# Ranking network on one core: second halves of the pair dots placed by identity matmuls instead of DMA, dots in two steps, new orders of work

## Chip, cores and metric

The kernel runs on one core of a Trainium2 chip. The metric is the device time in microseconds (us), the median of repeated runs. All times below are us unless marked ns. PE is the tensor engine, PEld its weight loads, DVE the vector engine, ACT the scalar engine, POOL the engine that issues the row gathers, SP the engine that issues the other DMAs.

## What is computed

For 1024 samples: a bottom network (13 → 512 → 256 → 128), 26 embedding rows of 128 values per sample fetched from 26 tables, the dot product of every pair of the 27 vectors (351 values), and a top network (480 → 1024 → 1024 → 512 → 256 → 1).

```
x = numerical_input
for w, b in bot_params: x = relu(x @ w.T + b)
emb = vmap(lambda tbl, idx: tbl[idx])(emb_tables, categorical_inputs.T)
concat = concatenate([x[:, None, :], transpose(emb, (1, 0, 2))], axis=1)
inter = einsum('bnd,bmd->bnm', concat, concat)
y = concatenate([x, inter[:, ti, tj], pad], axis=1)     # ti, tj: below the diagonal
for w, b in top_params[:-1]: y = relu(y @ w.T + b)
return y @ w.T + b
```

## The kernel before

The 1024 samples are 8 tiles of 128. A tile has two halves of 64 samples. Everything is unrolled, and each engine runs its own list of steps, written out by hand as a string of letters (`PE_PLAN`, `ACT_PLAN`, `DVE_PLAN`); engines meet only at semaphores. An engine runs its list strictly in this order, so a step that waits holds back all that stand behind it.

**Gathers.** POOL issues 208 indirect DMAs (line 364), 13 for each half of a tile, each bringing 128 rows into one of 16 ring slots of `gathered`. They follow one another without pause; the row numbers come first from four DVE operations on all 208 columns (lines 791 to 798).

**Turns (T).** PE transposes what has landed into PSUM (`turned`, line 400), in groups of 4, 3, 3 and 3 gathers per half; ACT and DVE copy each group into `vT` (line 541).

**Dots (d).** One step for each half: 64 products of 26 by 26 (one per sample), each in one of four 32-column strips of the array, into the PSUM tile `dots` (line 414). The trace shows every f32 matmul that is not a transpose as two records, so a step has 128.

**Pairs.** ACT and DVE copy the dots out. Four blocks per strip already stand in their right rows and go to `pairs` (line 552). The others go to `dots_j` (line 547) and from there by six small DMAs to their rows of `pairs` (lines 298, 303, 305), issued by SP, for three halves in part by ACT (`SPLIT_MOVES`).

**Split (s).** The top network works on each number as a high and a low part: ACT rounds (`xs`, lines 624 and 630), DVE subtracts (750, 753). Each product takes three matmuls: high by high, high by low, low by high.

**Top network (m, f, u, q, y).** Layers 1 and 2 for a tile: pieces m of 3 matmuls of 512 columns for each 128-row chunk (line 444). A block's result goes through DVE (`wide`, lines 765 and 769), is transposed back (f, line 457), and rounded and subtracted (642, 777). Layers 3 and 4 (u, line 474; q, line 492) and the last one (y, line 501) take two tiles at a time. Piece m of layer 1 with p = 1 of a tile needs all pairs of that tile.

**Start.** PE also computes the bottom network (b, line 389) in 28 blocks. The top weights arrive in 17 loads and are split into parts by ACT and DVE until about 63 us. Step z (line 508) is five matmuls whose result nobody reads.

The order around the end of the gathers, in letters: `f T mmm T m f d mmmmmm f mmm ff m m f ...`. The last T is the last turn of tile 7, the d behind it the dots of its second half.

Of the kernel before, what the change touches and what calls it, by code (L numbers as in the profile page):

```python
# [25 lines left out]
TURNS = (4, 3, 3, 3)  # L26
# [3 lines left out]
RING = 16  # L30
LANDINGS = 8
# [7 lines left out]
ONES_ROW = 95  # L39
PAD_ROW = 127  # L40
MOVES = 6

# [49 lines left out]
SPLIT_MOVES = ((0, 1), (1, 1), (7, 1))  # L92
# [5 lines left out]
GROUPS = ((0,1),(2,3),(4,5),(6,7))  # L98
GROUP_OF = [(g, group.index(t)) for t in range(TILES) for g, group in enumerate(GROUPS) if t in group]
GROUP_N = P * max(len(group) for group in GROUPS)  # L100
# [3 lines left out]
BLOCKS = [(0, 0), (0, 512), (1, 0), (1, 512)]  # L104
NW = len(BLOCKS)
WIDE = 512
BLOCK_PIECES = [[(0, 1), (1, 4)], [(0, 1), (1, 4)], [(0, 2), (2, 4), (4, 6), (6, 8)], [(0, 2), (2, 4), (4, 6), (6, 8)]]
LATER_PIECES = [(2, 0), (2, 1), (3, 0), (3, 1), (2, 2), (2, 3), (3, 2), (3, 3)]


def first_pieces(t):

    if t > 0 and GROUP_OF[t][1] == 0:
        return [(0, 0), (0, 1), (1, 0), (1, 1)]
    return [(0, 0), (1, 0), (0, 1), (1, 1)]


PIECES = [(t, i, p) for t in range(TILES) for i, p in first_pieces(t) + LATER_PIECES]

LOW_OF_PIECE = {(2, 0): 0, (3, 0): 0, (2, 2): 1}  # L120
# [6 lines left out]
END_PIECES = [(0, 0, 2), (0, 2, 4), (1, 0, 4)]  # L127
# [9 lines left out]
    bbbbbbbbbbbTbbTbbTTdbbbbTbbTbbbTbTdTbbbTmzTmmTfmfmmTdTmmmTTdmmmTmmfTfmmffTTmmmmTmmmmTfTdfTuuduTu  # L137
    TuuuuqTTqqmymdfmmTmfTTmTmdmmmmmmfmTmTTffmmmTfTmmmmmfmTdufTuTudTuuuTuTTqudqqmmyTfmmmTfTmTmdmmTmmm
# [3 lines left out]
    rrhwhwwhrwwhwwhrwbbwhrvwwhwhvwwshereeewwrwhvhrwwhrvwwbwheeMeerwsvwbhhvHsHeveeebveeMeebsHvHsHHvvH  # L142
    evHeeebbVeeVveeUUVUVUsvRRyeHeeesbHvveeeebsHvHHsvHHveeHeebvVbeeVeeUUvVUvsVUeReReebyHsvHveeeebsvHH
    vsHeHeeebvvHeHeeebVVvsUUVUvVUeReeRevyHsvHeeMeesHHHHHHVVUUVUVURRy
"""
DVE_PLAN = """
    rrlrlrlllrrllrvlrlrlrvllhllereereslvrrllhrlvrlllleereervlsllvlcllocsloveeeeveeceecvsooccsovovccv
    oeeeeoveeeeuuuuvsceeoecvesoveeeeccsovcvoocsvococeeeoveeveeeuuvusueeeecvocsvoeeeevccsvococsoevoee
    ecvcoeeoeevsuuvuueveeecvocsoeeeecscocoocococouuuu
# [8 lines left out]
BLOCK_LIST = [(t, i) for t in range(TILES) for i in range(NW)]  # L158
UNIT_LIST = [(g, m) for g in range(len(GROUPS)) for m in range(UNITS)]
# [3 lines left out]
def build(nc, xT, idx, tables, bw0, bw1, bw2, w0, w1, w2, w3, vecs, biases, last_bias, out):  # L163
    with ExitStack() as ctx:
# [19 lines left out]
        dots_j = sb("dots_j", [SMALL, SMALL, HALF], F32)  # L184
# [51 lines left out]
        pairs_set = sem("pairs_set")  # L236
        pairs_in = [sem(f"pairs_in{h}") for h in range(2)]
# [6 lines left out]
        lo_done = sem("lo_done")  # L244
        units_half = sem("units_half")
# [45 lines left out]

        def unit_in_bank(m, g):

            return acc[:, m % 2, 0:P * len(GROUPS[g])]

        def move_rows(queue, t, h, r):
            at, j = 32 * r + big_rows(r), small_first(r) - 1
            queue.dma_start(pairs[at:at + small_rows(r), t % 2, h].rearrange("p c b -> p (c b)"),
                            dots_j[0:small_rows(r), j:j + 3].rearrange("p j b -> p (j b)")
                            ).then_inc(pairs_in[h], 16)  # L300

        def move_first(queue, t, h):
# [7 lines left out]
        def _(sp):  # L310
# [21 lines left out]
            for t, h in HALVES:  # L332
                sp.wait_ge(small_act, 2 * t + h + 1)
# [11 lines left out]
        def _(pool):  # L345
# [24 lines left out]
        def _(pe):  # L370
# [33 lines left out]
            def dot(t, h):  # L404
                pe.wait_ge(vT_dve, 4 * t + 2 * h + 2)
                pe.wait_ge(vT_act, 4 * t + 2 * h + 2)
                pe.wait_ge(vT_bottom, 2 * t + h + 1)
                if t > 0:
                    pe.wait_ge(big_act, 2 * t + h - 1)
                    pe.wait_ge(big_dve, 2 * t + h - 1)  # L410
                for a in range(QROWS):
# [5 lines left out]
                last.then_inc(dots_done, 1)  # L417

            def piece(t, i, p):
                n, m = BLOCKS[i]  # L420
                if p == 0 and i >= 2:
                    pe.wait_ge(wide_copied, NW * t + i - 1)
                elif p == 0 and t == 0 and i == 0:
                    pe.wait_ge(*bottom_read(len(BOT_ORDER) - 1))
                    pe.wait_ge(*bottom_read(len(BOT_ORDER) - 2))
                elif p == 0 and t > 0:
                    g = GROUP_OF[t - 1][0]
                    if GROUP_OF[t][0] == g:
                        pe.wait_ge(wide_copied, NW * t + i - 1)
# [442 lines left out]
```

## Time and profile before

| | us |
|---|---|
| median of 3 runs (lowest, highest) | 322.01 (321.35, 322.18) |
| the profiled execution | 321.56 |
| its span, first to last instruction | 319.8 |
| PE busy | 302.2 (94% of the span) |
| POOL busy | 199.9 |
| DVE busy | 146.8 |
| ACT busy | 129.4 |

The profile is of one execution. The difference between its time and its span, 321.56 − 319.8 = 1.8, is start and end around the instructions. A busy time counts an instruction until its result is out, so busy instructions on PE overlap; where the pace matters it is read from start to start.

### The profile page before, as it was taken

The page shows a single profiled execution, that of the slowest core. Times are in us where ns is not written, and L with a number is a line of the kernel's source. Part 1 is how long each engine was busy: PE and PEld are TensorE (multiplying, and loading weights), DVE is VectorE, ACT ScalarE, POOL GpSimd, SP SyncE. Part 2 cuts the span into 40 slices and gives each one's busy share as a digit, 9 for nine tenths or more (in the row PEclk, how much of TensorE's full clock was granted, in tenths as well). Part 3 has the DMA queues.
Part 4 walks back from the last instruction along what each step waited for, and adds up shares of the span by engine and source line. Part 5 has one row for each costly group of instructions (what it writes and reads, how often), then busy time and mean ns, then how long its engine had stood idle before and what let it go on. Part 6 is the DMA issues. An engine that isn't in the chain of part 4 may idle for free.

```text
span 319.8 us, 8784 instructions
## 1 busy us (share of the span) xinstructions
PE 302.2 (94%) x3600; PEld 252.7 (79%) x3600; DVE 146.8 (46%) x344; ACT 129.4 (40%) x351; POOL 199.9 (63%) x216
## 2 busy tenths in 40 slices
PE   8996999898999799989999999999999999999996
PEld 5674667687788699768888899888889988878895
DVE  4575877844533342624525355244625352541301
ACT  2998496233311454323214455233414542320122
POOL 5777777777777777777777777777777772000000
PEclk9998799999999999999999999999999999999999
DMA  6999622222222222223222223232222221000000
GB/s 200 367 391 369 191 51 61 44 62 57 56 52 55 60 57 52 61 54 60 51 51 58 61 57 61 53 59 52 58 56 57 53 63 27 6 0 2 1 0 3
DMA packets 13852, 24.99 MB, mean 78 GB/s; under 512 B 5754, under 2 KB 7770, under 8 KB 13812
## 3 DMA queue, kind: packets, MB, share of 16 engines
q0 software_dynamic: 6656, 13.64, 19.9%
q1 hardware_dynamic: 6934, 10.76, 9.6%
q8 instruction: 29, 0.48, 0.6%
q14 instruction: 11, 0.09, 0.1%
q10 hardware_dynamic: 222, 0.01, 0.0%
HBM read 23.92 MB, written 0.00 MB: 75 GB/s over the span
## 4 chain that ended last, share of the span: by engine, by line
PE 77%; DMA 8%; issue 4%; DVE 3%; SPq 3%; ACT 2%; POOL 2%; ACTq 0%; DVEq 0%; POOLq 0%
PE acc L444 41%; PE acc L474 12%; PE dots L414 6%; PE turned L400 6%; DMA w_raw<-w 6%; PE flipped L457 4%; PE acc L492 3%; PE acc L389 3%; DMA gathered<-tables,rows_of 2%; SPq L323 2%; POOL gathered L364 2%; PE acc L501 1%; DVE w_lo L738 1%; PE acc L508 1%; DVE wide L765 1%
## 5 line engine op out<-in xcount | busy, mean ns | idle before, releaser
L364 POOL DMA_INDIRECT gathered<-tables,rows_of x208 | 198.4, 954 | 65.3 <-issue 58.2
L444 PE MATMUL acc<-w_hi,s_h 128*128 128x512 f32 x256 | 85.9, 400 | 0.0
L444 PEld LDWEIGHTS acc<-w_hi,s_h 128*128 128x128 f32 x256 | 48.1, 188 | 9.8
L444 PE MATMUL acc<-w_lo,s_h 128*128 128x512 f32 x128 | 50.0, 391 | 0.0
L474 PE MATMUL acc<-s_h,w_hi 128*128 128x256 f32 x256 | 48.9, 285 | 0.1
L444 PE MATMUL acc<-w_hi,xs 128*128 128x512 f32 x128 | 44.8, 405 | 0.4 <-ACT bottom L584 0.4
L474 PEld LDWEIGHTS acc<-s_h,w_hi 128*128 128x128 f32 x256 | 40.3, 189 | 0.9 <-issue 0.5
L642 ACT ACTIVATE s_h<-flipped 128x512 fp32r<-128x512 f32 x32 | 19.0, 598 | 42.2 <-PE flipped L457 41.8
L474 PE MATMUL acc<-s_h,w_lo 128*128 128x256 f32 x128 | 35.7, 279 | 0.0
L400 PE MATMUL turned<-ident,gathered 128*128 128x128 f32 x208 | 32.4, 276 | 3.1 <-DMA gathered<-tables,rows_of 3.1
L414 PE MATMUL dots<-vT 128*26 128x26 f32 x2048 | 28.3, 192 | 5.9 <-issue 2.8
L541 ACT COPY vT<-turned 128x384 f32<-128x384 f32 x32 | 16.5, 516 | 41.1 <-PE turned L400 40.7
L414 PEld LDWEIGHTS dots<-vT 128*26 128x26 f32 x2048 | 23.1, 103 | 12.6 <-issue 10.2
L541 DVE COPY vT<-turned 128x512 f32<-128x512 f32 (+1 forms) x32 | 19.9, 622 | 26.2 <-PE turned L400 26.1
L400 PEld LDWEIGHTS turned<-ident,gathered 128*128 128x128 f32 x208 | 24.6, 141 | 8.6 <-DMA gathered<-tables,rows_of 4.1
L777 DVE SCALAR_TENSOR_TENSOR s_h<-flipped,s_h 128x512 fp32r<-128x512 f32 x32 | 22.0, 689 | 18.0 <-ACT s_h L642 17.4
L444 PEld LDWEIGHTS acc<-w_hi,xs 128*128 128x128 f32 x128 | 24.1, 188 | 5.2 <-ACT bottom L584 0.7
L444 PEld LDWEIGHTS acc<-w_lo,s_h 128*128 128x128 f32 x128 | 24.1, 188 | 4.6
L552 DVE COPY pairs<-dots 26x48 f32<-26x48 f32 (+3 forms) x128 | 26.6, 208 | 2.2
L552 ACT COPY pairs<-dots 26x48 f32<-26x48 f32 (+3 forms) x128 | 23.9, 187 | 7.5 <-issue 6.0
L769 DVE TENSOR_TENSOR wide<-acc,bias 128x512 f32<-128x512 f32 x16 | 11.1, 691 | 32.7 <-PE acc L444 32.4
L389 PE MATMUL acc<-hb,bw_sb 128*128 128x256 f32 x80 | 24.4, 455 | 1.6 <-DVE hb L719 1.0
(56 smaller groups left out, 334.9 us busy)
## 6 DMA issues: line engine op xcount, KB each, us to landing
w_raw<-w SPq DMA_DIRECT2D x17, 512.0 KB, 13.7
gathered<-tables,rows_of POOLq DMA_INDIRECT x208
bw_sb<-bw SPq DMA_DIRECT2D x1, 512.0 KB, 3.8
bias<-biases SPq DMA_DIRECT2D x1, 512.0 KB
pairs<-dots_j SPq DMA_DIRECT2D x16, 10.5 KB
pairs<-dots_j SPq DMA_DIRECT2D x16, 8.2 KB
pairs<-dots_j SPq DMA_DIRECT2D x16, 6.0 KB
pairs<-dots_j SPq DMA_DIRECT2D x13, 3.8 KB
```

The costliest lines, as they stand in the source:

```text
L364: nc.gpsimd.indirect_dma_start(gathered[:, c % RING, :], None, tables, bass.IndirectOffsetOnAxis(ap=rows_of[:, c:c + 1], axis=0)).then_inc ...
L389: last = nc.tensor.matmul(acc[:, j % 2, 0:BOT_N], lhsT, rhs, start=(k == 0), stop=(k == len(terms) - 1))
L400: last = nc.tensor.transpose(turned[:, G % 2, e * P:(e + 1) * P], gathered[:, (first_fetch(G) + e) % RING, :], ident[:])
L414: last = nc.tensor.matmul(dots[32 * q:32 * q + TABLES, h, a * TABLES:(a + 1) * TABLES], vT[:, s, 0:TABLES], vT[:, s, 1:SLOT], start=True, ...
L444: last = nc.tensor.matmul(acc[:, i % 2, :], h[:, k, part, :], w[:, at:at + WIDE], start=(k == 0 and f == 0), stop=(k == KCH[n] - 1 and f = ...
L457: last = nc.tensor.transpose(flipped[:, i % 2, c * P:(c + 1) * P], wide[:, i % 2, c * P:(c + 1) * P], ident[:])
L474: last = nc.tensor.matmul(unit_in_bank(m, g), w[:, at:at + P], s_h2[:, k, part, 0:n], start=(k == 0 and f == 0), stop=(k == KCH[2] - 1 and ...
L541: return engine_copy(vT[:, HALF * h:HALF * (h + 1), slot:slot + 2 * n], turned[:, G % 2, 0:n * P].rearrange("p (m s) -> p s m", s=HALF))
L552: return engine_copy(pairs[32 * r:32 * r + rows, t % 2, h, :, b:b + QROWS], src[:, j:j + 3, :])
L642: nc.scalar.activation(out, flipped[:, i % 2, :].rearrange("p (c b) -> p c b", b=P), ACT.Relu).then_inc(hi_done, 1)
L769: nc.vector.tensor_tensor(dst, src, bias[:, m:m + WIDE], ALU.add).then_inc(wide_copied, 1)
L777: nc.vector.scalar_tensor_tensor(part[:, :, 1, at], flipped[:, i % 2, :].rearrange("p (c b) -> p c b", b=P), 0.0, part[:, :, 0, at].bitcas ...
```

## The change

1. For the second half of every tile (`PLACED`, all 8) the six DMAs are gone. `dots_j` now stands at partitions 32 to 45 of a 128-partition tile whose other rows are zero, and PE brings the values to their rows: seven matmuls (step S) with slices of the identity as weights, each in one 32-column strip, then one full matmul (step P) that adds the rows which stand right already. The result is in PSUM bank 0 of `dots`.
2. The split of the pairs falls into two (first half from `pairs`, second half from `dots`), so a tile has three split steps.
3. The dots of a half are two steps of 32 products.
4. Turns are of 4, 4, 4 and 1 gathers.
5. The row numbers of tile 0's first half are computed ahead of the others, so that POOL can begin.
6. DVE clears `pairs` for the placed halves (step z of its list), and clears `dots_j` once.
7. The pieces q are four, of two chunks each, alternating between the two outputs.
8. SP issues all remaining moves; step z of PE is not in the list any more.
9. All three lists are new.

The parts for groups of one tile (`alone`) are not used with these `GROUPS`.

```diff
-TURNS = (4, 3, 3, 3)
+TURNS = (4, 4, 4, 1)
+INDEX_PARTS = (slice(0, 2 * COLS), slice(2 * COLS, 2 * COLS * TILES))
+MOVED_FROM = 32
+PLACED = (0, 1, 2, 3, 4, 5, 6, 7)
-SPLIT_MOVES = ((0, 1), (1, 1), (7, 1))
+SPLIT_MOVES = ()
-END_PIECES = [(0, 0, 2), (0, 2, 4), (1, 0, 4)]
+END_PIECES = [(0, 0, 2), (1, 0, 2), (0, 2, 4), (1, 2, 4)]
...
-    TTmfmmfTmfdTfmmmmmTmmTTmfdfuuTuuTuuuTTuqdTqqmmTyfTmmmTmfdmmmmmmfmmmffmmfmmmmmmfmufuuuuuuuqqqy
+    mPmfmffmmmmfmmmmmfmufuuuuuuuqqqqy
...
             for t, h in HALVES:
+                if placed(t, h):
+                    continue
...
-            pool.wait_ge(idx_steps, 4)
+                    if c in (INDEX_PARTS[0].start, INDEX_PARTS[1].start):
+                        pool.wait_ge(idx_steps, 4 if c == 0 else 8)
...
-                for a in range(QROWS):
+                for a in range(QROWS // 2 * part, QROWS // 2 * (part + 1)):
...
+            def place_moved(t):
+                def put(r, row, rows, cols, j, first):
+                    part = dots[32 * r:32 * r + rows, 0, cols]
+                    k = (cols.stop - cols.start) // HALF
+                    nc.tensor.matmul(part, ident[:, MOVED_FROM - row:MOVED_FROM - row + rows],
+                                     dots_j[:, j:j + k].rearrange("p j b -> p (j b)"), start=first, stop=False,
+                                     tile_position=(0, 32 * r))
+                pe.wait_ge(small_act, 2 * t + 2)
+                pe.wait_ge(small_dve, 2 * t + 2)
+                pe.wait_ge(moved_zero, 1)
+                pe.wait_ge(big_act, 2 * t + 1)
+                pe.wait_ge(big_dve, 2 * t + 1)
+                every = slice(0, 3 * HALF)
+                put(0, 31, 32, every, 0, True)
+                put(1, -32, 32, every, 0, True)
+                put(2, big_rows(2), 32, every, small_first(2) - 1, True)
+                put(3, big_rows(3), 32, every, small_first(3) - 1, True)
+                put(0, big_rows(0), 31, every, small_first(0) - 1, False)
+                put(1, 30, 32, slice(0, 2 * HALF), 0, False)
+                put(1, big_rows(1), 31, every, small_first(1) - 1, False)
+            def place_own(t):
+                pe.wait_ge(big_act, 2 * t + 2)
+                pe.wait_ge(big_dve, 2 * t + 2)
+                nc.tensor.matmul(dots[:, 0, 0:3 * HALF], ident[:], pairs[:, t % 2, 1].rearrange("p c b -> p (c b)"),
+                                 start=False, stop=True).then_inc(placed_done, 1)
...
+                elif part == 2:
+                    act.wait_ge(placed_done, sum(k <= t for k in PLACED))
+                    dst, src = xs[:, 1:4, 0, HALF:P], dots[:, 0, 0:3 * HALF].rearrange("p (c b) -> p c b", c=3)
```

**Place 1, PE, around the last turn.** Before: second-layer pieces of tile 6 (`acc<-w_hi,s_h`), the last turn of tile 7 (three transposes), one more such piece, a transpose back and the dots of the last half in one step.

```order
L444 MATMUL acc<-w_lo,s_h 128x512
L444 MATMUL acc<-w_hi,s_h 128x512 x2
L444 MATMUL acc<-w_lo,s_h 128x512
L444 MATMUL acc<-w_hi,s_h 128x512
L400 MATMUL turned<-ident,gathered 128x128 x3
L444 MATMUL acc<-w_hi,s_h 128x512
L444 MATMUL acc<-w_lo,s_h 128x512
L444 MATMUL acc<-w_hi,s_h 128x512 x2
L444 MATMUL acc<-w_lo,s_h 128x512
L444 MATMUL acc<-w_hi,s_h 128x512
L457 MATMUL flipped<-ident,wide 128x128 x4
L414 MATMUL dots<-vT 26x26 x64
```

Now, from the turn before the last one (four transposes) on:

```order
L481 MATMUL turned<-ident,gathered 128x128 x4
L574 MATMUL flipped<-ident,wide 128x128 x4
L481 MATMUL turned<-ident,gathered 128x128
L527 MATMUL acc<-w_hi,xs 128x512
L527 MATMUL acc<-w_lo,xs 128x512
L527 MATMUL acc<-w_hi,xs 128x512 x2
L527 MATMUL acc<-w_lo,xs 128x512
L527 MATMUL acc<-w_hi,xs 128x512 x2
L527 MATMUL acc<-w_lo,xs 128x512
L527 MATMUL acc<-w_hi,xs 128x512
L527 MATMUL acc<-w_hi,s_h 128x512
L527 MATMUL acc<-w_lo,s_h 128x512
```

The last turn has one transpose, and it has moved ahead of two pieces: nine matmuls of layer 1 of tile 6 (its second block, `xs`) and six of its layer 2 (`s_h`; the rest of them stands behind the excerpt, then the first of the two dot steps). Before, these 15 stood ahead of the last turn. The rest behind the last turn is what stood there before, in nearly the same order, with the two dot steps apart and the steps of place 2 added.

**Place 2, PE, the new steps of tile 7.** The last rows of the last layer-2 piece of tile 6, then S, a layer-1 piece of tile 7 that needs only the bottom network's output, P, and the next such piece.

```order
L527 MATMUL acc<-w_hi,s_h 128x512
L539 MATMUL dots<-dots_j,ident 32x192 x4
L539 MATMUL dots<-dots_j,ident 31x192
L539 MATMUL dots<-dots_j,ident 32x128
L539 MATMUL dots<-dots_j,ident 31x192
L527 MATMUL acc<-w_hi,xs 128x512
L527 MATMUL acc<-w_lo,xs 128x512
L527 MATMUL acc<-w_hi,xs 128x512
L561 MATMUL dots<-pairs,ident 128x192
L527 MATMUL acc<-w_hi,xs 128x512
L527 MATMUL acc<-w_lo,xs 128x512
```

Before, nothing stood in place of the rows of lines 539 and 561.

**Place 3, DVE, start.** Before:

```order
L789 MEMSET bottom 128x256
L791 TENSOR_SCALAR idx_wrap<-idx_raw 128x208
L793 ISA idx_wrap<-idx_raw,idx_wrap 128x416
L795 TENSOR_SCALAR idx_raw<-idx_wrap 128x208
L798 ISA rows_of<-rows_of,idx_raw 128x416
L799 MEMSET pairs 128x768
```

Now:

```order
L959 MEMSET bottom 128x256
L960 MEMSET dots_j 128x896
L963 TENSOR_SCALAR idx_wrap<-idx_raw 128x26
L966 ISA idx_wrap<-idx_raw,idx_wrap 128x52
L969 TENSOR_SCALAR idx_raw<-idx_wrap 128x26
L973 ISA rows_of<-rows_of,idx_raw 128x52
L963 TENSOR_SCALAR idx_wrap<-idx_raw 128x182
L966 ISA idx_wrap<-idx_raw,idx_wrap 128x364
```

POOL's first gather waits for the fourth of these operations in either kernel; they now work on an eighth of the columns.

## Rows read from the trace of the kernel before

**Rows 1.** The page: busy time of the engines, share of the span, instructions

```profile
PE 302.2 (94%) x3600; PEld 252.7 (79%) x3600; DVE 146.8 (46%) x344; ACT 129.4 (40%) x351; POOL 199.9 (63%) x216
```

**Rows 2.** Who waited for whom: us in total, times, longest

```profile
PE turned L400 <- DMA gathered<-tables,rows_of: 3.1, 3, 1.6
...
ACT xs L630 <- DMA pairs<-dots_j: 10.3, 4, 4.7
```

**Rows 3.** Timeline of POOL: start, us, engine, line, operation, tiles, count, idle before

```profile
4.59 1.11 POOL L364 DMA_INDIRECT gathered<-tables,rows_of  x1 [2.25 <-DVE rows_of L798]
...
230.21 0.94 POOL L364 DMA_INDIRECT gathered<-tables,rows_of  x1 [0.30 <-issue]
...
261.43 0.94 POOL L364 DMA_INDIRECT gathered<-tables,rows_of  x1 [0.30 <-issue]
...
265.17 0.94 POOL L364 DMA_INDIRECT gathered<-tables,rows_of  x1 [0.30 <-issue]
```

**Rows 4.** Chain that ended last, around the last turns: start, us, what

```profile
253.94 3.16 DMA gathered<-tables,rows_of
...
264.26 0.55 PE turned L400 x3
264.81 4.14 PE acc L444 x18
```

**Rows 5.** Timeline of PE behind the last turn: steps f, d and m, and f with m behind it

```profile
269.03 0.48 PE L444 MATMUL acc<-w_hi,s_h 128*128 128x512 f32 x1
...
270.51 0.60 PE L457 MATMUL flipped<-ident,wide 128*128 128x128 f32 x4
271.04 1.27 PE L414 MATMUL dots<-vT 128*26 128x26 f32 x128
272.23 0.50 PE L444 MATMUL acc<-w_hi,s_h 128*128 128x512 f32 x1
272.57 0.40 PE L444 MATMUL acc<-w_lo,s_h 128*128 128x512 f32 x1
...
280.60 0.60 PE L457 MATMUL flipped<-ident,wide 128*128 128x128 f32 x4
280.95 0.48 PE L444 MATMUL acc<-w_hi,xs 128*128 128x512 f32 x1
```

**Rows 6.** Timeline of DVE at the start

```profile
2.92 0.27 DVE L791 TENSOR_SCALAR idx_wrap<-idx_raw 128x208 int32<-128x208 int32 x1 [1.78 <-DMA idx_raw<-idx]
3.93 0.38 DVE L798 CUSTOM_DVE_ANT_0 rows_of<-rows_of,idx_raw 128x416 uint16<-128x416 uint16 x1
```

**Rows 7.** Stretches of the dots (line 414 alone): PE busy, PEld busy, granted clock, DMA

```profile
206.89:207.49 0.60, 0.60 (x72) 0.60 (x74) 1.00 0.55 109
...
208.09:208.69 0.60, 0.52 (x35) 0.31 (x23) 1.00 0.53 109
271.04:271.64 0.60, 0.60 (x72) 0.60 (x74) 1.00 0.00 0
271.64:272.24 0.60, 0.60 (x79) 0.56 (x66) 1.00 0.00 0
```

**Rows 8.** Timeline of PE: the dot step that began at 139.56, and its idle time

```profile
142.45 0.40 PE L414 MATMUL dots<-vT 128*26 128x26 f32 x28 [1.51 <-issue]
```

**Rows 9.** The page's groups: busy us, mean ns of one, idle before

```profile
L414 PE MATMUL dots<-vT 128*26 128x26 f32 x2048 | 28.3, 192 | 5.9 <-issue 2.8
L552 DVE COPY pairs<-dots 26x48 f32<-26x48 f32 (+3 forms) x128 | 26.6, 208 | 2.2
```

**Rows 10.** Timeline of PE: step z, then a turn; and the idle time near the end

```profile
52.50 2.32 PE L508 MATMUL acc<-bottom 128*128 128x256 f32 x10
54.66 0.49 PE L400 MATMUL turned<-ident,gathered 128*128 128x128 f32 x3
...
313.23 0.28 PE L492 MATMUL acc<-s_h,w_hi 128*128 128x256 f32 x1
313.97 0.39 PE L492 MATMUL acc<-s_h,w_hi 128*128 128x256 f32 x1 [0.46 <-DVE s_h L785]
```

More of the change, by code:

```diff
@@ L38, with placed, moves_of, parts_in @@
 SMALL = 14
-ONES_ROW = 95
-PAD_ROW = 127
+ONES_ROW = 127
+LAST_ROWS = slice(96, 128)
+PAD = (1, 127)
+MOVED_FROM = 32
 MOVES = 6
+PLACED = (0, 1, 2, 3, 4, 5, 6, 7)
+def placed(t, h):
+    return t in PLACED and h == 1
+def moves_of(t, h):
+    return MOVES * sum(not placed(k, h) for k in range(t + 1))
+SPLITS = [(t, part) for t in range(TILES) for part in range(3 if t in PLACED else 2)]
+SPLIT_NO = {part: k for k, part in enumerate(SPLITS)}
+def parts_in(t):
+    return SPLIT_NO[t, 2 if t in PLACED else 1] + 1
 def big_first(r):
@@ L108, with alone @@
[L108 to L120, printed above, removed]
+PAIR_GROUPS = [g for g, group in enumerate(GROUPS) if len(group) == 2]
+GROUP_N = 2 * P
+def alone(t):
+    return len(GROUPS[GROUP_OF[t][0]]) == 1
@@ new lines @@
+BLOCKS = [(0, 0, 512), (0, 512, 512), (1, 0, 512), (1, 512, 512), (2, 0, 256), (2, 256, 256), (3, 0, 256)]
+LAST_BLOCK = len(BLOCKS) - 1
+BLOCK_PIECES = [[(0, 1), (1, 4)], [(0, 1), (1, 4)], [(0, 2), (2, 4), (4, 6), (6, 8)], [(0, 2), (2, 4), (4, 6), (6, 8)],
+                [(0, 4), (4, 8)], [(0, 4), (4, 8)], [(0, 2), (2, 4)]]
+BLOCK_LIST = [(t, i) for t in range(TILES) for i in range(len(BLOCKS) if alone(t) else 4)]
+BLOCK_NO = {block: k for k, block in enumerate(BLOCK_LIST)}
+HIDDEN_LIST = [(t, i) for t, i in BLOCK_LIST if i < LAST_BLOCK]
@@ new lines, with earlier, piece_order @@
+HIDDEN_NO = {block: k for k, block in enumerate(HIDDEN_LIST)}
+def earlier(t, i):
+    if i >= 2:
+        return t, i - 2
+    if t == 0:
+        return None
+    return t - 1, ((6, 5) if alone(t - 1) else (2, 3))[i]
+def piece_order():
+    order = []
+    for t in range(TILES):
+        g, u = GROUP_OF[t]
+        if t > 0 and alone(t - 1):
+            order += [(t, 0, 1), (t, 1, 1)]
+        elif t > 0 and u == 0:
+            order += [(t, 0, 0), (t, 0, 1), (t, 1, 0), (t, 1, 1)]
+        else:
+            order += [(t, 0, 0), (t, 1, 0), (t, 0, 1), (t, 1, 1)]
+        order += [(t, i, p) for i, p in [(2, 0), (2, 1), (3, 0), (3, 1), (2, 2), (2, 3), (3, 2), (3, 3)]]
+        if alone(t):
+            order += [(t, 4, 0), (t, 5, 0), (t, 4, 1), (t, 5, 1), (t, 6, 0)]
+            order += [(t + 1, 1, 0)] if t + 1 < TILES else []
+            order += [(t, 6, 1)]
+            order += [(t + 1, 0, 0)] if t + 1 < TILES else []
+    return order
@@ L533, in _ @@
                     keep_warm()
+                if step == "S":
+                    place_moved(next(moved))
+                if step == "P":
+                    place_own(next(own))
                 if step == "y":
@@ L826, in _ @@
                     unit_low(*next(units))
+                if step == "z":
+                    clear_pairs(next(clears))
 def kernel(**inputs):
```

299 lines of the change are left out of this document (183 added, 116 removed).

## Prediction

> **What bounds the kernel now.** I began with the busy times [rows 1]: PE 302.2 of a span of 319.8. That says PE-bound, and any matmul added to it looks like lost time. But a share is an average, so the waits came next [rows 2]. PE waited for gathers three times only, 3.1 in all, and never for the DMAs that move pairs. ACT waited 10.3 for these, with no loss to PE. So what the change removes, the moves, is hidden now, and the gain cannot be there.
>
> Then POOL's timeline [rows 3]. Its 208 gathers start at 4.59 and the last at 265.17, one every 1.249 (28 of them from 230.21 to 265.17), whatever PE does. 207 steps of 1.249 are 258.5; the stream took 260.6, so 2.1 are slow fetches, the first (1.11 for 0.94) among them. The reader is to see a second engine without a gap from 4.6 to 266.
>
> The chain around the last turns [rows 4] shows how near the two streams run. The gather that started at 253.94 had landed 3.16 later, and PE stood waiting. The one at 261.43 had landed when its turn started at 264.26, so within 2.8. The last, started at 265.17, had landed by about 268.0, and PE transposed it at 268.79 [rows 3, 5]: the piece behind begins at 269.03, and these three transposes take 0.24 from start to start. **PE reaches the last turn only 0.8 after the gather is there.** The kernel is bound by PE and by POOL at once, and behind the last turn there is a tail of pure PE work: from 269.03 to 319.8, 50.8. Hence the lower bound for any order: last landing, plus what PE still has to do behind the last turn.
>
> **The change, part by part.**
>
> *Index parts.* The first gather waits for four DVE operations, from 2.92 to 4.31, and starts 0.28 later [rows 3, 6]. On an eighth of the columns they cost at least an eighth, 0.25 with the gaps, and at most the 208 ns of a small DVE copy each, 0.9 [rows 9]; I take 0.5, nearer to the low end, since the 208 ns is a copy out of PSUM. First gather at 2.92 + 0.5 + 0.28 = 3.7, 0.9 earlier. The clearing of `dots_j` fits into DVE's 1.78 of waiting for the indices [rows 6]. Nothing else in the change touches POOL's pace: last gather at 265.17 − 0.9 = 264.3, landed 2.8 later at **267.1** (3.2 if it is as the one in rows 4: 267.5). The turns of four ask POOL's ring for no more than now.
>
> *The last turn and its tail.* It has one transpose, and can start at 267.1. But it has been moved ahead of 15 matmuls (place 1), which before stood ahead of it. 18 such took 4.14 [rows 4], so 15 take 3.45. They now lie behind the last landing.
>
> *Step S.* Seven matmuls, 1280 columns together, each in one strip. No row shows them. f32 columns: step z ran ten records of 256 columns in 2.16 from start to start [rows 10], 216 ns each, and an f32 matmul is two. One after another that is 1280/256 × 2 × 0.216 = 2.16. If the four strips run side by side, the longest strip (192 + 128 + 192 columns) sets it: 0.86, with a little for starting, 0.95. The dots speak for side by side: 72 records in 0.60 are 8.3 ns each [rows 7], where 26 columns at z's pace need 22. I take 0.95. The Trainium skill, TensorEngine Tiling (Array Packing), Key Properties, says that different tiles can load weights and multiply in parallel; by it the sum takes the same end, 0.95.
>
> *Step P.* 192 columns, twice: 0.32.
>
> *Entering and leaving the strips.* A transpose back followed by dots took 0.53 from start to start (270.51 to 271.04), of which 0.35 is its own (280.60 to 280.95); the first matmul behind dots took 0.34 against 0.23 [rows 5]. So 0.18 + 0.11 = 0.29 a visit. S adds one for each tile, the second dot step one for each half.
>
> *Dots in two steps.* The last step took 1.20 for 128 records, the one at 206.89 needed all of 1.7: the first 0.6 us hold 72 records in both, then one goes on and the other thins out to 35 in 0.6 [rows 7]. Another stood still for 1.51 with 28 records to go, released by "issue" [rows 8]. Short instructions outrun their supply. 32 products at a time stay in the quick part, so all would run at the pace of 1.20: 16 × 1.20 = 19.2 against 28.3 busy [rows 9] and that 1.5, 10.6 less; up to 16 more visits cost 4.6. Gain 6.0 on PE, at worst a loss of 4.6. In the tail there is none, since that step is quick already: there only the 0.29. The Trainium skill, Runtime: NRT & Kernel Launch, Instruction fetch mechanics, says that crossing a block of instructions is mostly hidden; by that the steps would all be alike and the split would only cost, 4.6. The rows speak against it.
>
> *End.* Waiting for the last unit's low part, PE starts nothing from 313.23 to 313.97 [rows 10]. The new order of q has another six matmuls there, about 0.7, which covers it: −0.7.
>
> *Rest.* Step z goes: −2.16 on PE, ahead of the last turn. Three splits instead of one pair, DVE's clears, and the moves gone from SP and ACT: zero, as ACT and DVE are busy 40% and 46% [rows 1]. If this cover failed, a second-half split (two operations, about 0.8 behind P) would be late for the first layer's second piece; there are 1.1 of PE work between.
>
> **Sum at the bound.** Tail: 50.8 + 0.1 (transpose) + 3.45 + 0.95 + 0.32 + 2 × 0.29 − 0.7 = 55.5. End: 267.1 + 55.5 = 322.6 against 319.8, +2.7.
>
> **Is PE there in time?** PE's whole balance: S, P and visits 8 × (0.95 + 0.32 + 0.29) = +12.5, dots −6.0, z −2.2, end −0.7: +3.6. The new start lets layer 1 begin with tile 0's second half already placed and without ACT's issue of moves; I give that 0 to 5. So PE alone would end at 318.4 to 323.4, mostly before the bound of 322.6: the gathers decide, and PE waits for them here and there. The profiled execution was 321.56, the median 322.01, 0.45 above. I put +2.7 on the median: **324.7**.
>
> **Rivals.**
>
> *A. PE decides, later still.* S one after another (+1.2 for each tile, +9.7) or dots no quicker in two steps (+10.6). PE then ends at 328 to 333 by the balance, or less where waits of before are gone as well; at the bound alone S costs 1.2. I take +6: 328.0. For it: PE is the fullest engine. Against it: the 8.3 ns records, the quick first 0.6.
>
> *B. The slow fetches do not come back.* If they come from something that the new orders move away from POOL, the stream ends up to 2.1 sooner: 322.6, no change to be measured. Against it: the very first is one of them, and DVE, ACT and SP do then what they did before.
>
> *C. Faster.* The gathers go quicker because 48 moves no longer share the DMA engines with them. It decides from 3.7/207 = 0.018 a gather on, 1.231 instead of 1.249; then PE's balance is what counts, at best 318.4, so 320.6. Against it: the pace is 1.249 in every row with and without moves, 0.94 of work and 0.30 of gap.
>
> **How the numbers follow.** A measurement of this kernel tells about 0.3% from no change, so "same" is 321.0 to 323.0. The forecast 0.56 (most of it between 323 and 327, a tenth of it in "same" by a start at 3.5 and smaller waits in the tail), A 0.24, B 0.12, C 0.08. Slower: 0.50 + 0.24 = 0.74; same 0.06 + 0.11 (of B) = 0.17; faster 0.08 and the 0.01 left of B, 0.09. The range leaves out C and the top of A: 321.3 to 329.0.
>
> **What would show it.** First gather at 3.5 to 4.1, last near 264.3, one every 1.249; PE's last single transpose right at its landing, with a wait for the gather on it; 55.5 from there to the end; S at 0.95 from start to start; the dot steps at 0.6 each without "issue"; no PE wait for pairs. The forecast is wrong if the last gather starts before 262, if PE reaches the last turn over 1 later than it lands (A), or if the tail is shorter than 54 though its matmuls are all there.

## The result, and the profile after

The changed kernel took **326.22 us** (median of 4 runs, 325.9 to 326.34). The kernel before took 322.01 beside it (321.35 to 322.18). The ratio is **1.0134**, 95% interval 1.0114 to 1.0154: slower, by little but clearly. A second measurement gave 326.25 and 1.0112 (1.0088 to 1.0136). In all medians and ratios here, executions more than 1.5% above the fastest of their kernel are left out. The forecast was 324.7, slower, in a range of 321.3 to 329.0. The profiled execution took 326.26, its span 324.5; the forecast for the span was 322.6. The step was forecast as +2.7 and came out as +4.2.

PE's and POOL's lines of the page, which answer to [rows 1], and the first lines of PE's waits, which answer to [rows 2]:

```profile
PE 311.0 (96%) x3718; PEld 254.9 (79%) x3718; DVE 153.9 (47%) x372; ACT 130.1 (40%) x359; POOL 201.6 (62%) x216
```

```profile
PE turned L481 <- DMA gathered<-tables,rows_of: 3.6, 6, 1.8
PE dots L498 <- ACT vT L664: 1.9, 2, 1.4
PE acc L527 <- DVE xs L912: 0.9, 1, 0.9
```

PE waits six times for a gather, 3.6 in all, and never for a move. The chain that ended last, by engine, has a large part in the gathers now:

```profile
PE 61%; POOL 18%; issue 10%; DMA 5%; ACT 2%; DVE 2%; POOLq 0%; DVEq 0%
```

POOL's 18% together with most of the 10% of issue (the gap between two gathers) and of DMA (their landings) is the stream. In the profile before, POOL's part of this chain was 2%. At the end of the stream the chain runs along POOL's gathers from 225.08 on, then through the landing of the last one, and from there on PE almost alone:

```profile
266.53 2.83 DMA gathered<-tables,rows_of
...
269.40 0.33 PE turned L481
```

*First gather* (timelines of DVE and POOL, against [rows 3, 6]). The four small operations take 0.18 to 0.19 each, and the gather starts at 4.14. I had 3.7.

```profile
3.02 0.18 DVE L963 TENSOR_SCALAR idx_wrap<-idx_raw 128x26 int32<-128x26 int32 x1 [0.94 <-DMA idx_raw<-idx]
3.67 0.19 DVE L973 CUSTOM_DVE_ANT_0 rows_of<-rows_of,idx_raw 128x52 uint16<-128x52 uint16 x1
```

```profile
4.14 1.25 POOL L445 DMA_INDIRECT gathered<-tables,rows_of  x1 [1.80 <-DVE idx_wrap L963]
...
266.53 0.94 POOL L445 DMA_INDIRECT gathered<-tables,rows_of  x1 [0.31 <-issue]
```

*The last turn* (timeline of PE, against [rows 5]). The last gather starts at 266.53, not at 264.3, and the single transpose at 269.40, 2.87 behind it.

```profile
268.24 0.60 PE L481 MATMUL turned<-ident,gathered 128*128 128x128 f32 x4
268.68 0.60 PE L574 MATMUL flipped<-ident,wide 128*128 128x128 f32 x4
269.40 0.33 PE L481 MATMUL turned<-ident,gathered 128*128 128x128 f32 x1
269.49 0.48 PE L527 MATMUL acc<-w_hi,xs 128*128 128x512 f32 x1
...
273.11 0.73 PE L498 MATMUL dots<-vT 128*26 128x26 f32 x64
273.78 0.66 PE L574 MATMUL flipped<-ident,wide 128*128 128x128 f32 x4
```

Such a group of four transposes takes 0.35 to 0.44 from start to start; the one at 268.68 took 0.72, so PE stood for about 0.3: it reached the last turn just before the gather landed. From 269.40 to 324.5 are 55.1; the forecast, which also counts the transpose, was 55.5. A dot step takes 0.67 here from start to start.

*Steps S and P* (the same timeline, tile 7; no row of before answers to them). S takes 0.99 from start to start here and 1.38 in one other tile; P takes 0.20 (0.19 to 0.41 in seven tiles, 1.42 in one):

```profile
284.86 1.06 PE L539 MATMUL dots<-dots_j,ident 128*32 128x192 f32 x14
285.85 0.50 PE L527 MATMUL acc<-w_hi,xs 128*128 128x512 f32 x1
...
286.65 0.49 PE L561 MATMUL dots<-pairs,ident 128*128 128x192 f32 x2
286.85 0.53 PE L527 MATMUL acc<-w_hi,xs 128*128 128x512 f32 x1
```

*The whole of PE.* All matmuls by kind of step, each step counted up to the start of the next. A wait is therefore in the step ahead of it, also a wait for a gather:

| | before | after | difference |
|---|---|---|---|
| dots d | 31.3 | 25.6 | −5.7 |
| S | 0 | 8.3 | +8.3 |
| P | 0 | 3.6 | +3.6 |
| pieces m | 137.4 | 139.6 | +2.2 |
| f and u | 63.0 | 65.1 | +2.1 |
| step z | 2.2 | 0 | −2.2 |
| bottom b | 36.4 | 33.0 | −3.4 |
| T, q, y | 43.3 | 43.1 | −0.3 |

### The profile page after: what moved, and what is told of

Its sections match the earlier page's. It is cut to its first block, busy times and chain, and to the rows that moved or that the text cites. A ratio compares the mean times of both kernels' runs of the same rounds, so it can differ in the third digit from the quotient of the medians.

```text
span 324.5 us, 9048 instructions
## 1 busy us (share of the span) xinstructions
PE 311.0 (96%) x3718; PEld 254.9 (79%) x3718; DVE 153.9 (47%) x372; ACT 130.1 (40%) x359; POOL 201.6 (62%) x216
## 4 chain that ended last, share of the span: by engine, by line
PE 61%; POOL 18%; issue 10%; DMA 5%; ACT 2%; DVE 2%; POOLq 0%; DVEq 0%
PE acc L527 27%; POOL gathered L445 18%; PE acc L591 9%; PE acc L470 7%; PE turned L481 5%; DMA gathered<-tables,rows_of 5%; PE dots L498 4%; PE flipped L574 3%; PE acc L609 3%; PE dots L539 2%; PE acc L618 1%; DMA idx_raw<-idx 1%; PE dots L561 1%; ACT w_hi L717 1%; ACT flipped L725 1%
## 5 line engine op out<-in xcount | busy, mean ns | idle before, releaser
L527 PE MATMUL acc<-w_hi,s_h 128*128 128x512 f32 x256 | 87.1, 402 | 0.1
L527 PE MATMUL acc<-w_hi,xs 128*128 128x512 f32 x128 | 47.0, 414 | 0.9 <-DVE xs L912 0.9
L947 DVE SCALAR_TENSOR_TENSOR s_h<-flipped,s_h 128x512 fp32r<-128x512 f32 x32 | 21.9, 689 | 28.6 <-ACT s_h L788 28.4
L498 PEld LDWEIGHTS dots<-vT 128*26 128x26 f32 x2048 | 22.1, 105 | 11.1 <-issue 7.1
L664 ACT COPY vT<-turned 128x512 f32<-128x512 f32 (+1 forms) x32 | 15.1, 471 | 35.2 <-PE turned L481 34.9
L498 PE MATMUL dots<-vT 128*26 128x26 f32 x2048 | 26.5, 193 | 2.5 <-ACT vT L664 1.9
L664 DVE COPY vT<-turned 128x512 f32<-128x512 f32 x32 | 22.1, 689 | 13.6 <-PE turned L481 13.0
L670 DVE COPY dots_j<-dots 14x224 f32<-14x224 f32 x32 | 12.5, 390 | 28.4 <-PE dots L498 28.0
L527 PE MATMUL acc<-w_lo,xs 128*128 128x512 f32 x64 | 25.3, 395 | 0.0
## 6 DMA issues: line engine op xcount, KB each, us to landing
pairs<-dots_j SPq DMA_DIRECT2D x8, 10.5 KB
```

What stands on the lines that cost most here:

```text
L498: last = nc.tensor.matmul(dots[32 * q:32 * q + TABLES, h, a * TABLES:(a + 1) * TABLES], vT[:, s, 0:TABLES], vT[:, s, 1:SLOT], start=True, ...
L527: last = nc.tensor.matmul(acc[:, i % 2, 0:cols], h[:, k, part, :], w[:, at:at + cols], start=(k == 0 and f == 0), stop=(k == KCH[n] - 1 an ...
L664: return engine_copy(vT[:, HALF * h:HALF * (h + 1), slot:slot + 2 * n], turned[:, G % 2, 0:n * P].rearrange("p (m s) -> p s m", s=HALF))
L670: return engine_copy(dots_j[MOVED_FROM:MOVED_FROM + SMALL, :, b:b + QROWS], src[:, 0:SMALL, :])
L947: nc.vector.scalar_tensor_tensor(part[:, chunks, 1, at], flipped[:, i % 2, 0:cols].rearrange("p (c b) -> p c b", b=P), 0.0, part[:, chunks ...
```

## The experiments

Twelve measurements, one of them (after_again) of the changed kernel once more. The time is the median; the ratio is to the kernel before, run beside it on the same chip. "Last gather" and "last turn" are starts in the profiled execution, "tail" is the span's end less the last turn.

| kernel | us | ratio (95%) | last gather | last turn | tail |
|---|---|---|---|---|---|
| before | 322.01 | 1 | 265.17 | 268.79 | 51.0 |
| changed | 326.22 | 1.0134 (1.0114, 1.0154) | 266.53 | 269.40 | 55.1 |
| a_moves_back | 355.5 | 1.1071 (1.1016, 1.1126) | 292.16 | 296.02 | 56.6 |
| a_double_s | 329.38 | 1.0226 (1.0185, 1.0268) | 267.24 | 271.83 | 56.2 |
| a_lead | 326.86 | 1.0166 (1.0106, 1.0225) | 266.57 | 269.88 | 55.0 |
| a_low_memset | 324.81 | 1.0102 (1.0055, 1.0149) | 263.62 | 267.92 | 55.4 |
| b_dots_two | 322.76 | 1.0006 (0.9976, 1.0035) | 265.22 | 269.81 | 51.2 |
| b_small | 323.55 | 1.0027 (0.9998, 1.0055) | 265.54 | 269.37 | 51.1 |
| b_small_dots | 322.05 | 0.9990 (0.9965, 1.0015) | 265.42 | 269.55 | 50.7 |
| a_lead_mid | 325.10 | 1.0057 (1.0026, 1.0087) | 261.70 | 268.35 | 55.2 |
| after_again | 326.25 | 1.0112 (1.0088, 1.0136) | 266.41 | 269.25 | 55.4 |
| a_last_back | 326.79 | 1.0125 (1.0099, 1.0151) | 267.01 | 273.06 | 52.4 |
| a_no_s | 325.79 | 1.0096 (1.0061, 1.0130) | 267.66 | 270.98 | 54.2 |
| a_dots_one | 328.93 | 1.0184 (1.0142, 1.0227) | 267.20 | 273.48 | 54.7 |

The profiles differ in one thing that no edit aimed at: when the bottom network is done and layer 1 begins. PE works at half pace in some stretches before that (last section). The first piece of layer 1 starts at 47.40 in the changed kernel, 46.64 in after_again, 47.35 in a_lead_mid, 48.25 in a_double_s, 48.28 in a_last_back, 49.05 in a_low_memset, 51.13 in a_dots_one, 51.61 in a_lead and 51.66 in a_no_s. Where PE then waits for no gather, nothing takes such a difference up.

**a_moves_back.** The new orders without the placing: all moves by DMA.

```diff
-PLACED = (0, 1, 2, 3, 4, 5, 6, 7)
+PLACED = ()
-    ... bSbPT ... fSPmTT ... (PE_PLAN)
+    ... bbT ... fmTT ... (no S, no P; one split a tile in the other lists)
```

> The changed kernel without the placement: PLACED is empty, S and P gone, the second halves moved by DMA again, one split of the pairs per tile; all other orders as in the changed kernel. PE has 8 x (0.99 + 0.33) = 10.5 us less to do. Theory 1 (two streams: PE's work and POOL's gathers, whose last landing plus PE's tail sets the end): the stream stays at its pace, so only the tail's 1.3 us and little else are gained: 1 to 3 us faster than the changed kernel (323 to 325), and PE's waits for gathers grow from 3.6 us by 6 or more. Theory 2 (PE's work alone sets the end): about 10 us faster, 316. Theory 3 (the moves are then late, since the orders leave them no time): PE waits for the split of the pairs, up to 3 us a tile, and nothing is gained.

355.5. A large wait of PE, of a kind that it did not have before, and ACT's wait for the moves, which was 10.3 before [rows 2]:

```profile
PE acc L527 <- DVE xs L912: 24.9, 6, 7.6
```

```profile
ACT xs L768 <- DMA pairs<-dots_j: 25.9, 8, 4.7
```

The new orders put the first layer so near behind the dots that PE waits 2.5 to 7.6 for the split numbers, six times. Theory 3 had the kind of wait, at up to 3 a tile. So the placing is what lets these orders run; with the moves by DMA they cost 29. The converse, the placing with the orders of before, was not tried, so what the placing alone is worth stays open.

**a_double_s.** Step S issued twice (the moved pairs count twice).

> The changed kernel with the seven matmuls of S issued twice (the second time added to the first, so the moved pairs count twice). Adds 8 x about 0.95 us on PE. Theory 1: part of it disappears in the 3.6 us that PE waits for gathers, so 4 to 7 us slower than the changed kernel (330 to 333). Theory 2: all of it shows, 7.6 us (334). If S's strips ran one after another rather than side by side, the second set would cost 2.1 us each time, 17 us.

+3.2 (the span +3.5) for 6.6 more of S (8.3 to 14.9 in all, 0.82 a set), less than either theory. A second set behind the first costs less than the first's 0.99, so the strips work side by side. About half of the extra work does not show: 1.4 of it in shorter waits for gathers (3.6 to 2.2), the rest in steps that took less, dots above all (24.5 for 25.6). PE now starts the last turn 4.6 after the gather's start, so PE is the late one.

**a_low_memset.** The suspicion was that the slow fetches come from DVE. In the changed kernel 11 fetches run longer than 0.97; the worst are at 52 to 60, while DVE subtracts the high parts of the weights from the whole. Timeline of POOL, then of DVE:

```profile
51.17 0.95 POOL L445 DMA_INDIRECT gathered<-tables,rows_of  x1 [0.30 <-issue]
52.43 1.43 POOL L445 DMA_INDIRECT gathered<-tables,rows_of  x1 [0.30 <-issue]
54.16 0.95 POOL L445 DMA_INDIRECT gathered<-tables,rows_of  x1 [0.30 <-issue]
55.41 1.52 POOL L445 DMA_INDIRECT gathered<-tables,rows_of  x1 [0.30 <-PE turned L481]
```

```profile
51.82 1.22 DVE L890 TENSOR_TENSOR w_lo<-w_raw,w_hi 128x1024 fp32r<-128x1024 f32 x1
...
54.29 0.69 DVE L947 SCALAR_TENSOR_TENSOR s_h<-flipped,s_h 128x512 fp32r<-128x512 f32 x1 [0.17 <-ACT s_h L788]
54.90 1.22 DVE L890 TENSOR_TENSOR w_lo<-w_raw,w_hi 128x1024 fp32r<-128x1024 f32 x1
```

A fetch that starts while such a subtraction runs ends 0.81 to 0.82 behind its end (52.43 + 1.43 against 51.82 + 1.22; 55.41 + 1.52 against 54.90 + 1.22). An operation with one of its two inputs in PSUM does not do this: of the 28 fetches that start under `s_h<-flipped,s_h` or `w_lo<-w_raw,flipped`, 26 take 0.94 or 0.95; of the other two, one (71.96) also meets an operation from SBUF, and one (40.88, 1.21) stays unexplained.

```diff
-                    nc.vector.tensor_tensor(w_lo[:, cols], w_raw[:, cols], w_hi[:, cols].bitcast(F32), ALU.subtract
-                                            ).then_inc(w_lo_done, 2)
+                    nc.vector.memset(w_lo[:, cols].bitcast(F32), 0.0).then_inc(w_lo_done, 2)
```

> The changed kernel with DVE's five operations for the low parts of the weights of layers 3 and 4, which read two SBUF tiles each (w_raw and w_hi), replaced by memsets of the same tiles to zero (0.8 to 0.9 us for 1.2; the low parts of these weights are left out). Theory 1 with the slow fetches caused by DVE operations with two SBUF inputs: the fetches at 52 to 60 that took 1.43 to 1.52 take 0.94 again, the last gather starts about 2 us sooner (264.5), and the end is 1 to 2 us sooner. If the slow fetches have another cause (the DMA load of that stretch), they stay. Theory 2: the stream may move, the end stays within 0.5 us.

Timeline of POOL and of DVE, same place:

```profile
52.33 0.94 POOL L445 DMA_INDIRECT gathered<-tables,rows_of  x1 [0.30 <-issue]
53.58 0.94 POOL L445 DMA_INDIRECT gathered<-tables,rows_of  x1 [0.30 <-issue]
```

```profile
51.98 0.91 DVE L890 MEMSET w_lo<- 128x1024 f32 x1 [0.28 <-issue]
53.65 0.91 DVE L890 MEMSET w_lo<- 128x1024 f32 x1 [0.16 <-issue]
```

Every fetch of this stretch is 0.94 again, and over all 208 the excess over 0.944 falls from 3.9 to 1.1. The cause of these slow fetches is shown. The last gather came 2.9 sooner, and the end only 1.4 (1.0 by the ratios): PE was now the late one (last turn 4.3 after its gather, no wait for gathers left). Of its being late, 1.65 was there before layer 1 began.

**a_lead** and **a_lead_mid.** Four gathers replaced by plain DMAs of the same size: the first four (from ACT), or the gathers 26 to 29 (from SP), so that POOL is 5.0 ahead.

```diff
+                    if 26 <= c < 30:
+                        continue
                     nc.gpsimd.indirect_dma_start(
...
+            for c in range(26, 30):
+                sp.dma_start(gathered[:, c % RING, :], tables[c * P:(c + 1) * P, :]).then_inc(lead_in, 16)
```

> The changed kernel with its first four gathers replaced by plain DMAs from ACT (rows 0 to 511 of the tables instead of the indexed ones), so that POOL's stream is four gathers ahead. The ring takes back part of the lead at gather 16, which waits for the first turn at 21.3 to 21.8; about 2.4 us stay. Theory 1: last gather at about 264, and 1.5 to 2.4 us faster than the changed kernel (324 to 324.7). Theory 2: no difference (326.2).

> The changed kernel, with the four gathers 26 to 29 brought by plain DMAs of the same size from SP (rows of the tables that do not depend on the indices, so the values differ), so that POOL runs 5.0 ahead from there on and the start is as it was. Theory 1 (the change ends late because PE waits for gathers and the last landing comes late): PE's waits for gathers, 3.6, go, and the end is about 3 sooner, 323. Theory 2 (PE's own work is what decides, waits for gathers are made up for by slack): no more than 0.5 sooner, 325.7 to 326.2.

The first, 326.86, looks like no effect, but is not a clean test: POOL lost its lead at once to the ring (it stood 5.25 before the gather at 24.77), and layer 1 began at 51.6, not 47.4. The added DMAs need not be the cause of that, since a_dots_one has the same late beginning without them. PE then waited for no gather at all. The second is clean, but for one wait for a gather of 1.6 that is left. Its start is that of the changed kernel (47.35), POOL ends 4.8 sooner, and the last turn 1.05 sooner; the span is 323.6. So PE, almost without a limit from POOL, gives 323.6 in this execution; the ten of the median lie between 323.19 and 325.68. Theory 1 wanted 3 less, theory 2 at most 0.5; the medians say 1.1, the ratios (1.0057 against 1.0134 and 1.0112) 1.8 to 2.5; the gain lies between the two theories. A part of the waits for gathers only held PE back from waits for something else (for `vT`, 3.3 now).

**a_last_back.** The last turn behind the 15 matmuls again: `TfTmmdfm` in the list of PE becomes `TfmmTdfm`.

> The changed kernel, with the single transpose of the last turn moved back behind the 15 matmuls it had been moved ahead of. Theory 1 (my prediction: PE stands waiting at the last turn, and the 3.45 of matmuls behind it are lost time): the tail is 3.45 shorter and starts about when the gather lands plus what PE was late, so about 3 sooner, 323. Theory 2 (PE reaches the last turn when it lands, because it has as much to do as POOL; where the turn stands then costs nothing): 0 to 0.4 sooner, 325.8 to 326.2.

326.79 against 326.25 for the unedited kernel beside it. Where the last turn stands costs nothing, as theory 2 said: PE did the 15 matmuls ahead of it instead of behind, the tail is 2.7 shorter, and begins 3.7 later. The gather was there long before (started at 267.01, turned at 273.06).

**a_no_s.** Without step S.

> The changed kernel without the seven matmuls of step S (the moved pairs are left out; the waits and step P stay). PE has 8.3 less from start to start, and up to 8 visits to the strips less at 0.29. Theory 1 (gathers and the tail behind them decide): only what stands in the tail counts, 0.95 + 0.29 = 1.2 sooner, about 325. Theory 2 (PE's own work decides, with the gathers close behind): more than that, up to where the gathers stop it: the run with POOL 5 ahead gained 0.9 by the gathers, so here PE gains 1.2 in the tail and at most about 1 before it, since PE would then wait for each landing: 324 to 325. Theory 3 (PE alone): 8 to 10 sooner, 316 to 318.

325.79 (324.28 to 327.56), too wide to be told from 326.25. Theory 3, PE alone, with 316 to 318, is out. In the profiled execution (327.00) PE waited elsewhere: 2.7 for DVE's `pairs`, 3.7 for `vT`. And at the end it waited for both last landings, as the rule "last landing plus tail" has it:

```profile
269.32 0.66 PE L481 MATMUL turned<-ident,gathered 128*128 128x128 f32 x4 [0.31 <-DMA gathered<-tables,rows_of]
...
270.98 0.33 PE L481 MATMUL turned<-ident,gathered 128*128 128x128 f32 x1 [0.57 <-DMA gathered<-tables,rows_of]
```

This execution had a slow beginning (layer 1 at 51.66), in which POOL too lost 2.75; told in the last section. So how much the removal of S is worth on PE stays open.

**a_dots_one.** Dots in one step again, at the second step's place.

> The changed kernel with the dots of a half in one step of 64 products again, at the place of the second step. The prediction's terms: dots back to 28.3 to 31.3 from 25.6, visits 16 fewer (-4.6). Theory 1 (two steps save about 6 on PE less what the visits cost): PE has 1 to 6 more, waits for slow stretches (issue) come back, and the end is 0 to 3 later, 326.2 to 329. Theory 2 (the gain of two steps is eaten by the visits, as in the kernel before with two steps alone, 0.4 of 322): within 0.5 of the changed kernel. Fewer but longer stalls before pairs could also make it later by the moves of first halves, which would show as waits for xs.

+2.7, with executions from 326.3 to 330.55; the profiled one took 329.97. The dot steps take 28.6 for 25.6, and the turns, with the waits in them, 2 more; PE starts the last turn 6.3 after its gather, and waits for none. But 3.7 of this profile's time were lost before layer 1, which the edit does not explain. The fair partner is a_lead, with two dot steps, as late a beginning (51.61 against 51.13) and no wait for gathers either. From the first piece of layer 1 to the end are 277.1 in a_dots_one (span 328.2) and 273.3 in a_lead (324.9). So in these orders two steps save PE some 3.8 by one pair of profiles; how much of the +2.7 end to end is this, and how much the beginning, is not told apart.

**b_dots_two, b_small, b_small_dots.** Parts of the change put into the kernel before: dots in two steps (the second behind the next m, u, b, q or T); early row numbers, no step z and four alternating pieces q; and all of these.

```diff
-END_PIECES = [(0, 0, 2), (0, 2, 4), (1, 0, 4)]
+END_PIECES = [(0, 0, 2), (1, 0, 2), (0, 2, 4), (1, 2, 4)]
-                for a in range(QROWS):
+                for a in range(QROWS // 2 * part, QROWS // 2 * (part + 1)):
```

> The kernel before, with nothing changed but the dots: each half in two steps of 32 products, the second behind the next piece, unit, bottom block or turn. Theory 1 (my prediction's terms: 9.6 to 10.6 less of dots, up to 4.6 more of entering and leaving strips) says PE gains about 6 and so waits longer for gathers; the end then comes only as much sooner as PE was late at the last turn, 0.8, less 0.3 for the extra visit in the tail: about 0.5 faster, 321.5. Theory 2 (the split costs, since the quick part is set by something else, as the trace after with steps of 0.66 and 0.9 to 1.47 may say): sum of dot steps unchanged or longer, PE later, 324 to 327. In the trace the sum of the dot steps from start to start was 31.3 before and 25.6 in the changed kernel; theory 1 wants about 26 here.

> The kernel before with three small parts of the change alone: row numbers of the first half ahead, no step of five matmuls that nobody reads, four end pieces that alternate. Theory 1 (bound by gathers and the tail of PE behind them, PE 0.8 late at the last turn): first gather 0.45 sooner, tail shorter by about 0.5 at the end pieces, PE has 2.2 less to do: 1.0 to 1.5 faster, 320.5 to 321.0. Theory 2 (the earlier gathers collide with the start, as in the run with the lead, and the slow fetches grow): 322, no change.

> The two kernels above together: the kernel before with dots in two steps, early row numbers, no unread step, alternating end pieces. If gathers plus tail decide, the gains of PE are hidden, and it is at most 0.5 from the one with the small parts alone (320.5 to 321.5). If PE decides somewhere else than at the end, the gains add up: 316 to 319.

None can be told from the kernel before. In b_dots_two the dots fell from 31.3 to 27.4, pieces m rose by 2.2 (the visits) and turns by 2.8 (stalls, in another place than before). In b_small the first gather came 0.57 sooner (4.02) and the last 0.37 **later** (265.54): more of the fetches met the subtractions (line 740 there; POOL's timeline).

```profile
55.75 1.70 POOL L366 DMA_INDIRECT gathered<-tables,rows_of  x1 [0.30 <-issue]
57.75 1.30 POOL L366 DMA_INDIRECT gathered<-tables,rows_of  x1 [0.30 <-issue]
```

The excess there is 3.0 for 2.1. So an earlier start was given back at 54 to 60, in the kernel before as in the changed one. b_small_dots, the best guess at a version that beats both, does not: 0.9990 (0.9965, 1.0015). All three came out later than the theory of gathers plus tail had them (321.5, 320.5 to 321.0, 320.5 to 321.5).

**after_again.** The changed kernel, unedited, beside a_last_back, a_no_s and a_dots_one.

> The changed kernel once more, unedited, on the chip of the three kernels beside it, to have its scatter and a partner for each: every theory expects the same time over the kernel before as the first time, 1.011 to 1.015.

326.25, ratio 1.0112: as the first time. The profile repeats the reading at the last turn: last gather at 266.41, its turn 2.84 later, tail 55.4. All nine executions of the changed kernel lie between 325.90 and 326.54.

## Why the forecast was right, point by point

**The mechanism held.** "The gathers decide, and PE waits for them here and there": PE was at the last turn when the last gather landed, in both profiles of the changed kernel. "Last landing plus tail" gives 266.53 + 2.83 + 55.1 = 324.5, the span. In a_no_s PE waits for the last landing too. It stops holding as soon as PE has more to do or the stream less: a_double_s, a_low_memset, a_lead_mid.

**But the 15 matmuls (3.45 of the 4.7 by which the tail was to grow) are not what the change costs.** a_last_back puts them ahead of the last turn again and gains nothing, where the prediction's rule, taken alone, would have given about 3. PE had lost time by waits for gathers further ahead (3.8 in that run, 3.6 in the changed kernel), and carried it to the end. Counted that way, PE's own work ends at 320.7 to 321.7 (an estimate, below), its waits for gathers add 3.6, and that is 324.3 to 325.3, the measured span again. The two counts meet here; the prediction rested on the first alone, and that the other gives the same end is partly luck.

**The tail, 55.5, was right** (55.1). Its parts: S 0.99 for 0.95; the strips do work side by side. P 0.20 for 0.32. The 15 matmuls, up to the dots, took 3.62 for 3.45. The steps q of the last two tiles went from 4.24 to 3.63, −0.6 for −0.7.

**The last landing, 267.1, was the term that was off**, by 2.3. First, the four small DVE operations: 0.18 to 0.19 each where I had 0.1, so 4.14 for 3.7, +0.4; the upper end of my bounds, 0.9, was the measured one (0.84 from 3.02 to 3.86). Second, the slow fetches: 3.9 where I had carried over the 2.1 of before, +1.8. With the tail 0.4 shorter, and the 0.45 put on for the median not met (median 326.22, profiled 326.26), this makes the 1.5 by which 324.7 fell short. "Nothing else in the change touches POOL's pace" was the step that failed. Rival B had the cause right in kind (something that the orders move against POOL) and its sign wrong: the orders brought more of it, and the earlier start too, as b_small shows.

**"PE alone would end at 318.4 to 323.4" fits, but its parts do not.** Spans with no wait for gathers, or one: 323.6 (a_lead_mid, one of 1.6), 323.3 (a_low_memset), 324.9 (a_lead). The last two began layer 1 late; from there to the end they took 274.3 and 273.3, which behind the changed kernel's 47.4 would be 320.7 to 321.7, an estimate. By parts: S and P 11.9 with their stalls for 10.2 without; dots −5.7 for −10.6, since two steps are 2 × 0.66 at best against one of 1.20, and the mean step took 0.80; the visits, at most the +4.3 in m, f and u, where waits for gathers are counted too, for 6.9. Together +10.5 for +6.5: dots too good and visits too dear cancel only in part. "32 products at a time stay in the quick part" was the wrong one of these: of the changed kernel's 32 steps 15 take 0.66 or less and 17 take 0.71 to 1.47. Why they differ stays open, as does the prediction's reason (instructions that outrun their supply), which no run tests.

**Rival A** (PE decides, S serial) fell: S is 0.99, not 2.16. **Rival C** fell: the pace is 0.94 and 0.30 in the changed kernel too, with 48 moves less. Of the signs, the first gather (4.14) fell just outside 3.5 to 4.1, and the dot steps were not at 0.6.

**Where the gain of the change went.** It takes the DMA out of the second half's path, and its orders use that. But the moves were hidden before, and what bounds the kernel, the gathers and PE's sum, it does not touch, except to add 11.9 to PE and 1.4 to the stream.

## What to carry to other kernels

When two engines run without a gap for the whole kernel, price an edit on both, and take the later of "last landing plus tail" and "PE's sum": here they were 324.5 and about 321, with 3.6 of waits between, and easing the gathers alone was worth 1.1 and 1.4 (a_lead_mid, a_low_memset), while taking 8.3 of work from PE alone gave 0.5, not to be told from nothing (a_no_s). Before comparing two profiles, look where each stands when the common part begins. Do not carry over the sum of slow instructions as a constant: find what each one overlaps with, since a new order changes it. And start times gained at the front are only worth something if nothing between front and end gives them back.

## What the hardware showed that I had not expected

**DVE stretches the gathers that POOL issues.** A fetch of 0.94 took up to 1.95 (a_last_back) when it started under a 1.22 us subtraction with both inputs in SBUF; under copies from PSUM and under memsets of the same 1024 columns it took 0.94. The fetch ends 0.81 to 0.82 behind the subtraction, so one that starts when less than 0.13 of it is left loses nothing. Short operations from SBUF do it too (`s_h<-relu,s_h`, 0.42 us, from 183.52), and so does a cast with a single input, from SBUF to SBUF (`w_hi<-w_raw`, 31.56 to 32.24):

```profile
31.95 1.11 POOL L445 DMA_INDIRECT gathered<-tables,rows_of  x1 [0.30 <-issue]
183.64 1.10 POOL L445 DMA_INDIRECT gathered<-tables,rows_of  x1 [0.30 <-issue]
```

```profile
31.56 0.68 DVE L876 CAST w_hi<-w_raw 128x1024 fp32r<-128x1024 f32 x1
183.17 0.76 DVE L955 TENSOR_TENSOR s_h<-relu,s_h 128x256 fp32r<-128x256 f32 x2 [0.65 <-ACT s_h L804]
```

Nine of the changed kernel's eleven slow fetches end 0.81 to 0.82 behind such an operation. The Trainium skill, SBUF — State Buffer, Who interferes with whom, says that a DVE instruction with two SBUF inputs contends with a GpSimd instruction that reads SBUF, and that descriptor generation should not be blocked by it (marked there as inferred). The first half of this agrees with the rows. The second can't be carried over to these gathers, which were held by exactly such a subtraction. An indirect gather also reads its row numbers (`rows_of`) in SBUF, so the rows do not tell which part of its work was held.

**PE begins at half pace for a time that differs from execution to execution.** Eight matmuls of the bottom network, in the changed kernel and without S (timelines of PE):

```profile
8.38 3.78 PE L470 MATMUL acc<-hb,bw_sb 128*128 128x256 f32 x8
...
13.48 1.99 PE L470 MATMUL acc<-hb,bw_sb 128*128 128x256 f32 x8
```

```profile
13.80 3.78 PE L470 MATMUL acc<-hb,bw_sb 128*128 128x256 f32 x8
```

The view gives a granted clock of 1.00 for the stretches of both, but the trace holds no clock entry that early: its first stands at 12.4 in the changed kernel and at 23.2 in a_no_s, which is where full pace begins in each. Where there are entries, the half pace is the lower of the two clock levels (1.2 of 2.4 GHz), in after_again early on and in a_dots_one later (stretches, PE alone: busy, clock, DMA):

```profile
8.30:11.50 3.20, 3.20 (x8) 0.50 1.02 362
```

```profile
44.60:47.90 3.30, 3.30 (x27) 0.50 0.35 65
```

Full pace came near 12 to 13 in the changed kernel and before, at 17 to 18 in a_moves_back, a_lead, a_dots_one and b_small_dots, at 23 in a_no_s and b_small. A second fall, to 0.50 for 3.4, lies at 42.8 to 48.4 in a_low_memset, a_dots_one and a_lead, and not in the changed kernel. A late PE also lets the ring of landing slots run full, and then POOL stands (timeline of POOL, a_no_s):

```profile
26.83 0.95 POOL L445 DMA_INDIRECT gathered<-tables,rows_of  x1 [2.75 <-PE turned L481]
```

So where PE's pace changes late, both streams lose, and a single profile's first 50 us say little about an edit; this blurs a_no_s, a_dots_one, a_lead and b_small above all. The kernel before had in its own profile a clock of 0.50 from 29.5 to 36.3, where the changed one had 1.00. By count, 31 of the bottom network's matmuls took 0.4 to 0.6 from start to start before and 17 in the changed kernel; at 0.23 more than at full pace each, that is about 3.2 (an estimate) of the 3.4 less for the bottom network, so most of that gain is the clock and not the new order. What sets the moment of the change was not tried.
